# Order of gathers and first cross products on GpSimd in the last layer of a four-layer graph network

## The edit

In each turn the call of `gather` moves behind the wait for `ux_made` and the first call of `cross`. The gathers, their number and their tiles stay as they are, and no other engine's list is touched.

```diff
                         for u in range(TURN):
                             t = lambda n, off=0, k=None: value(n, it, u, off, k)
                             prev = (u - 1) % 4
-                            gather((u + 1) % 4, it * 16 + 16 * ((u + 1) // 4 + 1))
                             wait("ux_made", t("ux_made"))
                             cross(v, 0, lambda i, n: uv[:, :, 1, i:i + n, :], pay[u], F[u % 2], "a_crossed")
+                            gather((u + 1) % 4, it * 16 + 16 * ((u + 1) // 4 + 1))
 
                             lk = logit[prev % 2]
                             wait("lsum_made", t("lsum_made"))
```

## The computation

```python
msg_s = (s_n @ Ws_src)[src] + (s_n @ Ws_dst)[dst]
msg_v = (v_n, Wv_src)[src] + (v_n, Wv_dst)[dst]          # einsum over channels
w1 = rbf @ W_rbf
m1_s, m1_v = _cg_tp(msg_s, msg_v, y0, y1, w1 ...)         # holds w * cross(v, y1): "first kind"
a = sum(leaky(m1_s @ W_alpha) * alpha_dot)                # logits, 4 heads
alpha = softmax of a over the edges with the same dst
val_v = (m1_v @ Wv_val) * sigmoid(val_s @ Wg);  val_s = sigmoid(m1_s @ Ws_val)
m2_s, m2_v = _cg_tp(val_s, val_v, y0, y1, w2 ...)         # holds cross(val_v, y1): "second kind"
agg = segment_sum(alpha * [m2_s @ Ws_vlin, m2_v @ Wv_vlin], dst)
...
```

## The kernel as it stood

| what | value |
|---|---|
| median of 3 runs | 10,890.83 us |
| the profiled execution, its span | 10,899.04 us, 10,897.2 us |
| busy over the whole span: TensorE, VectorE, ScalarE, GpSimd | 73%, 71%, 44%, 66% |
| busy in 900 us inside the loop (9000 to 9900): TensorE, VectorE, ScalarE, GpSimd | 807.56, 815.59, 630.14, 665.90 us |
| turns in those 900 us (gathers issued, two a turn) | 95 (190) |
| granted TensorE clock there | 1.00 of full speed |
| start of a turn's first gather, two turns in a row | 9500.20, 9509.43 us |
| VectorE's `msg` addition L2703 that reads the gathered rows | 0.48 us, at 9508.72 us |
| TensorE's `summed` group L2582, after `z_made` of VectorE | 0.80 us, at 9508.50 us |

### One profiled run, no edit

One profiled execution on the slowest core, in us unless ns is written; L12 is line 12 of the kernel. 1 busy time (PEld: TensorE's weight loads), 2 busy tenths in 40 slices (PEclk: granted clock), 3 DMA queues, 4 the chain that ended last, 5 costly groups with the idle time before them and its releaser, 6 DMA issues. The chain is left out here.

```text
span 10897.2 us, 243067 instructions
## 1 busy us (share of the span) xinstructions
PE 7961.8 (73%) x60118; PEld 5794.5 (53%) x60119; DVE 7784.3 (71%) x26426; ACT 4832.5 (44%) x16219; POOL 7210.0 (66%) x12018
## 2 busy tenths in 40 slices
PE   3323223269997888867777786888898889889887
PEld 1000000057775666644444444777777777777776
DVE  6333333458887777745555587899999899889987
ACT  0000000046664555522222103777767766776675
POOL 2777777777775777717777102777777777777775
PEclk9555555689998999969999897999999999999998
DMA  5111101023333333313333691000000000000000
GB/s 152 29 29 29 29 25 29 22 58 77 77 77 66 82 82 82 81 38 91 90 90 89 117 200 26 21 21 21 21 21 21 21 21 21 21 21 21 21 21 22
DMA packets 828472, 567.97 MB, mean 52 GB/s; under 512 B 588110, under 2 KB 763941, under 8 KB 825674
## 3 DMA queue, kind: packets, MB, share of 16 engines
q0 software_dynamic: 218720, 330.70, 11.9%
q1 hardware_dynamic: 596842, 196.50, 10.0%
q10 hardware_dynamic: 12480, 35.51, 0.9%
HBM read 482.70 MB, written 79.57 MB: 52 GB/s over the span
## 5 line engine op out<-in xcount | busy, mean ns | idle before, releaser
L2441 POOL DMA_INDIRECT l_source_rows<-node_table,l_edge_rows x866 | 856.2, 989 | 944.1 <-DMA l_edge_rows<-rows_by_dst 689.1
L585 PE MATMUL rank<-onehots,upper_h 128*128 128x427 f16 x812 | 374.0, 461 | 1379.3 <-DVE pos L536 1373.3
L535 DVE CUSTOM_DVE_ANT_0 junk<-rank,onehots 128x401 f16<-128x401 f32 x812 | 457.5, 563 | 1167.0 <-POOLq L609 1166.6
L1710 POOL DMA_INDIRECT l2s_node_rows<-node_table,l2s_edge_rows x864 | 868.7, 1005 | 499.2 <-issue 263.1
L1327 POOL DMA_INDIRECT l1s_tile_rows<-node_table,l1s_tile_rows x864 | 858.7, 994 | 359.3 <-issue 248.8
L585 PEld LDWEIGHTS rank<-onehots,upper_h 128*128 128x128 f16 x812 | 81.5, 100 | 1867.0 <-DVE pos L536 1865.9
L605 POOL DMA_INDIRECT rows_by_src<-row_s,pos_i x812 | 783.9, 965 | 432.5 <-issue 428.3
L908 POOL DMA_INDIRECT l_source_rows<-node_table,l_edge_rows x880 | 878.5, 998 | 279.0 <-issue 208.2
L605 POOL DMA_INDIRECT rows_by_dst<-row_d,pos_i x812 | 785.8, 968 | 267.3 <-issue 267.0
L1723 ACT ACTIVATE l2s_rows_by_edge<-l2s_node_rows,l2s_edge_rows 128x160 f32<-128x160 f32 x864 | 299.2, 416 | 865.3 <-DMA l2s_node_rows<-node_table,l2s_edge_rows 865.3
L976 PE MATMUL l_p_sum<-l_messages,l_node_onehot 128*128 128x384 f32 x1728 | 610.0, 496 | 6.3 <-ACT l_messages L930 3.4
(11 more groups left out here) (580 smaller groups left out, 27405.1 us busy)
## 6 DMA issues: line engine op xcount, KB each, us to landing
l_xv_by<-h_turned_l SPq DMA_DIRECT2D x120, 320.0 KB
l_source_rows<-node_table,l_edge_rows POOLq DMA_INDIRECT x1746
l_xs_by<-h_turned_l SPq DMA_DIRECT2D x40, 640.0 KB
rows_by_src<-pad_rows_s ACTq DMA_DIRECT2D x16, 1053.0 KB
l1s_tile_rows<-rows_by_src SPq DMA_DIRECT2D x216, 78.0 KB
l2s_edge_rows<-rows_by_src SPq DMA_DIRECT2D x216, 78.0 KB
l_edge_rows<-rows_by_dst SPq DMA_DIRECT2D x220, 72.0 KB, 2.1
l_edge_rows<-rows_by_dst SPq DMA_DIRECT2D x433, 36.0 KB
```

What stands on the lines that cost most here:

```text
L535: nc.vector.tensor_tensor_reduce(junk[:, t % SETS, RS], rank[:, 1, t % STREAMS, RS], hots[:, t, RS], 1.0, 0.0, ALU.mult, ALU.add, pos[:, k ...
L585: nc.tensor.matmul(to, K["upper_h"][:, way, :], hots[:, (t - STREAMS) % TPC, :], start=False, stop=False, skip_group_check=True)
L1710: pool.indirect_dma_start(xg[k][:, s, :], None, table, bass.IndirectOffsetOnAxis(ap=pay[k][:, s, S_DST:S_DST + 1].bitcast(U32), axis=0)).t ...
L2441: pool.indirect_dma_start(xg[u][:, s, :], None, K["table0"], bass.IndirectOffsetOnAxis(ap=pay[u][:, s, D_SRC:D_SRC + 1].bitcast(U32), axis ...
```

## Expected

No single engine was taken to fill a turn; VectorE and TensorE, nearly full, hand work back and forth. A loss of 0 to 43 us over the loop, likeliest about 10, led to 10,898 us, between 10,865 and 10,970.

## On the chip

The kernel needs nearly the same time, 0.24% more.

| | before | after |
|---|---|---|
| median of 15 runs | 10,894.24 us | 10,922.84 us |
| lowest to highest | 10,884.72 to 10,909.17 us | 10,904.98 to 10,935.02 us |
| span of the profiled execution | 10,897.2 us | 10,923.5 us |
| from the first to the last `msg` of the loop, by the trace | 4,081.4 us | 4,106.1 us |
| busy in the whole span: TensorE, VectorE | 7,961.8, 7,784.3 us | 8,027.3, 7,603.9 us |

The ratio is 1.0024, with a 95% interval of 1.0016 to 1.0032: slower by 28.6 us between the medians. That is a change of 0.24%, clear of the noise. The loop of the last layer holds nearly all of it: 24.7 us of the 26.3 us between the two spans.

The account below looks back on a forecast made before the run.

Parts of the forecast that it names:

- Idle time only moves: GpSimd in the last layer's loop: its 1.2 us idle in nearly every turn moves from the logits to the weighted vectors.
- The earlier products help nobody: First cross products on GpSimd: they start at about 9501.95 instead of 9502.50, and no engine gains from it.
- The casts begin 0.7 us later and TensorE gets them at most 0.1 us late: GpSimd's logit casts: begin about 9506.45 instead of 9505.71, last ends near 9507.95; TensorE starts at 9508.1 instead of 9508.06.
- the sum: Whole last-layer loop: 0 to 0.1 us lost a turn, 0 to 43 us over 432 turns, most likely about 10.
- The next matmul group waits for VectorE anyway: TensorE's matmul group after the casts' hand-over: it waits for VectorE until 9508.50, whether or not the casts come late.
- The rows land in time: Gathered rows: they come 3.9 us later, landing near 9508.0, before the addition at 9508.72 that reads them.
- A gain would need a calmer VectorE, which no row shows: Faster side: only if gathers in their new place disturb VectorE less; faster by over 0.2% got chance 0.15.

## Looking back

### Why the prediction held only in its range

**The cause.** The kernel got slower by 0.24%; the prediction gave that direction 0.33 and a change within 0.2% 0.52, so the likelier outcome just missed. The change put both gathers, 2.3 us of GpSimd's time, between the first cross products and the split of the logits, on which TensorE waits soon after. Before, GpSimd had 1.2 us of idle time just ahead of that split, and it served as a buffer. The change spent it elsewhere: GpSimd now idles before the cross products, which nobody is waiting for. It cost 28.6 us, and the 24.7 us of them that the trace finds in the loop fall into two parts of nearly the same size. In the steady turns TensorE starts its transposes of the logit parts (L2577) later, 0.40 us in the four turns of a loop body; it gets most of it back where it no longer waits for VectorE, and 0.11 us stay, 12 us over 108 bodies. In every 54th turn GpSimd stalls for nearly 2 us ahead of a gather; seven such stalls cost 17.5 us instead of 4.8 us, since the logit parts now stand right behind them, TensorE waits up to 1.8 us, and its clock falls behind six of the seven waits. With one gather in front and one behind the cross products, which keeps the early products and lets the parts start when the logits are there, the kernel took 10,888 us (ratio to before 0.9993, 0.9984 to 1.0002). With the old order and only the logit parts (and the cross products behind them) made about 0.7 us later it took 11,074 us.

**Idle time only moves: right. The earlier products help nobody: not settled.** The wait for the logits fell from 498.7 us to 1.6 us and one of 540.2 us for the products' input appeared. With the gathers left out the products ran early, too, and the loop body took 37.74 us; that is less than the mean of 37.84 us before, but more than the 37.60 us that the kernel before takes in half of its stretches.

**The casts begin 0.7 us later and TensorE gets them at most 0.1 us late: right on the mean, from a margin that isn't typical.** Counted from the addition that opens a turn, the last part's end moved by 0.5 to 0.7 us at the medians of the four turns. But the margin was read from one turn, in which the part was ready 0.84 us ahead of L2577. That turn came from a roomy stretch. The kernel before changes between stretches, at each stall: in some the part is ready 0.8 to 0.9 us early and a body takes 37.6 us, in others 0.2 us early (the hand-over alone is 0.15 us) and it takes 38.1 us. In three turns of four the changed kernel has no margin at all. The mean delay of L2577 is 0.10 us a turn, the upper end of the 0 to 0.1 us in the sum, which would be 43 us over the loop. What the loop kept of it is 12 us, close to the 10 us called likeliest, and that is in part luck: it is the balance between 0.35 us a body lost against the roomy stretches, from one of which the margin was read, and 0.2 us gained against the tight ones, which the prediction didn't know of.

**The next matmul group waits for VectorE anyway: right, and that is why it stayed small.** From L2577 to that group (L2582) the four turns took 2.06 us before and 1.48 us after, so of the delay at L2577 most came back.

**The rows land in time: right in the steady turns.** The addition that reads the gathered rows waited for them ten times in the whole loop, 7.4 us in all; seven of these waits, 5.3 us, came with the stalls.

**What the sum lacked: the stalls.** The list of waits of the kernel before holds them, as a longest wait of 2.1 us ahead of a gather beside a usual one of 0.3 us, and that figure was not followed up. They are 12.7 us of the result, as much as the steady loss. With them and with the 12 us of the steady turns the same sum gives 10,891 + 25 = 10,916 us. The range of 10,865 to 10,970 us held the 10,923 us, and the point, 10,898 us, was 25 us too low; it stood 7 us above the time before, where the sum's own likeliest term of 10 us gives 10,901 us. The 7 us that are left are the 3 us by which 15 runs put the kernel before higher than its first three did, and about 4 us outside the loop or of no cause that was followed.

**A gain would need a calmer VectorE, which no row shows:** VectorE did get calmer, and it paid little. VectorE's busy time fell by 180 us over the span. L2737, which used to run beside GpSimd's subtraction and now runs beside a gather, fell from 0.54 to 0.27 us, L2727 from 0.48 to 0.28 us and L2775 from 0.35 to 0.29 us, while the running maximum L2729, which now meets the subtraction, rose from 0.28 to 0.53 us. VectorE doesn't bound the loop alone, and the time came back as waiting: ahead of two of its operations (L2768 and L2706) it waited 309.5 us for TensorE instead of 127.2 us.

### What to carry to other kernels

In a software pipeline with in-order engines, an engine's idle time is worth something where it stands: just ahead of a hand-over to the engine that paces the loop it absorbs jitter and rare stalls, and moving it behind work that nobody waits for gives that away. Before reordering, take the margin at each hand-over from many turns and from the tightest stretch, not from one turn, and look at the longest wait of each line as well as at its total. Splitting a long block (one gather ahead, one behind) can keep both the early start and the buffer: here it took back the loss, with 10,888 us, but made nothing measurably faster than the kernel before.

### What the runs showed of the hardware

- A stall of GpSimd's gathers by count: the gap ahead of every 108th gather of 128 rows is 2.0 to 2.1 us instead of 0.31 us in the kernels before and after, 2.70 us with the cross products between the two gathers of a turn, and 1.5 to 1.6 us with both gathers between the products and their subtraction. It moved with the gather and came at the same gather numbers in all kernels with gathers. What it is for, no run shows.
- TensorE's granted clock can fall behind one wait of 1.70 us in a loop that is otherwise dense, and the transposes then take 1.51 us instead of 0.85. Behind the seven stalls it fell six times in the changed kernel and twice with one gather in front and one behind the products (waits of up to 1.3 us). In the kernel before it fell once, behind a wait of 0.63 us that the end of the loop body followed with another of 0.83 us (the same pair came twice more, with 0.86 and 0.83 us, without a fall), and with both gathers between the products and their subtraction it never fell, though TensorE waited up to 1.1 us there. With the logit parts made late in the old order it fell three times, once with no stall near. The length of one wait alone doesn't settle it.
- A small VectorE maximum with both inputs in SBUF is held up by a running GpSimd subtraction, and not by a running gather: L2729, four elements wide, took 0.16 us beside a gather (with both gathers between the products and their subtraction) and 0.53 us when it met the subtraction of 0.65 us, and it ended with it (started at 9500.18, ended at 9500.71, against 9500.70). The Trainium skill, "SBUF — State Buffer", section "Who interferes with whom", says that such a VectorE instruction and a GpSimd instruction that reads SBUF exclude each other, and that whichever starts first keeps the shared ports to its end; the trace agrees with these numbers.
- The kernel before runs in stretches of 54 turns with bodies of 37.6, 37.9 or 38.1 us within one execution, and passes from one to another at a stall. The stalls hit the second and the fourth turn of a body by turns; behind the three later ones in a fourth turn it ran at 37.6 us, behind the three in a second turn at 38.1 us. The kernels with one gather moved, with both gathers ahead of the subtraction and without gathers kept one rhythm each (37.74, 37.78, 37.74 us). What picks the rhythm, no run shows.
